# A rearranged schedule in a four-layer conditioned sequence block: front, attention loop and last steps

### Which function is being tuned?

```python
# x (2, 1024, 256), cond (2, 64); all float32
def layer0(x, t):                        # attention, then SwiGLU
    a = gamma_a(t) * rmsnorm(x) + beta_a(t)
    q, k, v = split16(a @ W_q.T), split16(a @ W_k.T), split16(a @ W_v.T)   # 16 heads of 16
    p = softmax(0.25 * einsum('bnqd,bnkd->bnqk', q, k))
    x = x + alpha_a(t) * (einsum(p, v) @ W_o.T)
    f = gamma_f(t) * rmsnorm(x) + beta_f(t)
    return x + alpha_f(t) * (silu(f @ gate.T) * (f @ hidden.T) @ out_w.T + out_b)
def layer1(x, t): return (layernorm(x) * w + b + tanh(t @ lin.T + lin_b)) * w + b
def layer2(x, t):                        # gelu gate, quantized rows, ternary down weights
    u = (x * scale(t) * rsqrt(ms(x))) @ up.T
    return act_quant(val(u) * gelu(gate(u))) @ weight_quant(down).T + x
def layer3(x, t):                        # adapter, its weights generated from t
    Wd_b = Wd + 0.1 * (t @ Wdd.T + bdd);  Wu_b = Wu + 0.1 * (t @ Wdu.T + bdu)
    return x + relu(x @ Wd_b.T + bd) @ Wu_b.T + bu
```

### Which lines change?

The turn of a unit's maxima comes after row 1 of the next unit, not row 0; a window of the loop takes exactly two rows, and turns and generated groups are issued at its head. The denominators are loaded before the maxima's rows and the stack, not at the end of a unit's list, and inverted at row 13, not 9. In the front the loads are ordered by waits, the weights come in two parts, v of the first two chunks is projected earlier, and four more staging buffers (`qk_more`) hold the parts of q and k. The rows ahead of the loop alternate with half projections. In the loop's last steps, which have no rows left, TensorE makes products that nobody reads (`hold_row`).

```diff
-            if row == 0 and u:
+            if row == 1 and u:
                 items.append(("turn", u - 1))
-            for n, after in zip(groups, (7, 12)):
+            for n, after in zip(groups, (7, 11)):
...
-        while at < len(items) and (rows < 2 or items[at][0] != "row"):
+        while at < len(items) and rows < 2:
...
+        qk_more = place("qk_more", [P, 4, 2, CH], F32R)
...
-    jobs = ([("q", c, m) for ms in ((0, 2), (1, 3)) for c in (0, 1) for m in ms]
+    jobs = ([("q", c, m) for c in (0, 1) for m in (0, 2)]
             + [("v", c, h) for c in (0, 1) for h in range(2)]
+            + [("q", c, m) for c in (0, 1) for m in (1, 3)]
...
+        def qk_slot(n):
+            return qk_sb[:, n % 4] if not 4 <= n < 8 else qk_more[:, n % 4]
... (SyncE, front)
+                load_x(0)
                 sp.dma_start(condw[:, 0:2 * D], condw_in[:, 0:2 * D]).then_inc(cond_loaded, 16)
                 sp.dma_start(cond[:], cond_in).then_inc(cond_loaded, 16)
-                sp.dma_start(w1_raw[:], w1_in).then_inc(w1_loaded, 16)
-                sp.dma_start(x_t[:, :, cs(1)], x_v[:, :, cs(1)]).then_inc(x_loaded[1], 16)
+                sp.wait_ge(x_loaded[0], 16)
+                load_x(1)
+                sp.dma_start(w1_raw[:, :, 0:D], w1_in[:, :, 0:D]).then_inc(w1_loaded[0], 16)
+                sp.wait_ge(x_loaded[1], 16)
+                sp.dma_start(w1_raw[:, :, D:], w1_in[:, :, D:]).then_inc(w1_loaded[1], 16)
+                load_x(2)
...
+                sp.wait_ge(neg_loaded, 32)
...
+                sp.wait_ge(ones_set, 6)
+                load_stack(2)
                 for n in range(2):
                     load_group(n)
-                sp.wait_ge(ones_set, 6)
-                load_stack(2)
                 load_unit(0)
... (SyncE, unit u of the loop)
                     if u:
                         store_av(u - 1)
+                    if u % 2 == 0 and u >= 2:
+                        load_denominators((u - 2) // 2)
+                    if u + 1 < UNITS:
+                        load_neg(u + 1)
                     if u % 2 == 1 and u >= 3:
                         store_denominators((u - 3) // 2)
                     if u + 1 < UNITS:
-                        load_neg(u + 1)
+                        sp.wait_ge(neg_loaded, 32 * (u + 2))
...
                         load_unit(u)
-                    if u % 2 == 0 and u >= 2:
-                        load_denominators((u - 2) // 2)
... (ScalarE)
-                    if n >= 4:
-                        act.wait_ge(qk_stored[n % 4], PARTS_INC * (n // 4))
+                    if n >= 8:
+                        act.wait_ge(qk_kept(n), PARTS_INC * (n // 4 - 1))
... (VectorE)
-                        if item[2] == 9 and item[1] >= 4 and item[1] % 2 == 0:
+                        if item[2] == 13 and item[1] >= 4 and item[1] % 2 == 0:
                             invert(item[1] // 2 - 2)
... (TensorE)
+                def hold_row(t, half):
+                    to = slice(64 * t, 64 * t + ROWS)
+                    nc.tensor.matmul(ps[:, MAX_BANK + t, :], q_st[slot_of(QUADS - 1)][to, 0:P],
+                                     k_st[slot_of(QUADS - 1)][to, 0:CH], start=True, stop=True)
                 def beside(items_now, scores_now):
                     scores_now = list(scores_now)
+                    rows = [item for item in items_now if item[0] == "row"]
                     for item in items_now:
+                        if item[0] == "turn":
+                            turn_maxima(seq[item], item[1])
+                        elif item[0] == "hyp":
+                            generate(seq[item], item[1])
+                    for place in range(4):
+                        if scores_now and place < 3:
+                            score(scores_now.pop(0))
+                        if rows:
+                            _, u, row = rows[place // 2]
+                            max_row(seq["row", u, row], u, row, place % 2)
+                        elif scores_now:
+                            hold_row(place // 2, place % 2)
                     for m in scores_now:
                         score(m)
+                def prefill(items_now, between):
+                    for item in items_now:
+                        if item[0] == "turn":
+                            turn_maxima(seq[item], item[1])
+                        else:
+                            for half in range(2):
+                                max_row(seq[item], item[1], item[2], half)
+                        for project, n, part in between[:1]:
+                            project(n, part)
+                        between = between[1:]
...
-                for n in range(12):
-                    beside(plan[0][2 * n:2 * n + 2], ())
-                    if n < 8:
-                        project_qk(8 + n)
-                    else:
-                        project_v(n - 4)
-                beside(plan[0][24:], ())
+                prefill(plan[0], [(project_qk, n, part) for n in range(8, 16) for part in range(2)]
+                        + [(project_v, n, part) for n in range(4, 8) for part in range(2)])
```

More of the change, by code:

```diff
@@ L277, in build @@
         cursor[0] = attn_at
[L278 to L279 removed]
+        q_first, k_first = place("q_st0", [P, 2 * S], F32R), place("k_st0", [P, 2 * S], F32R)
+        second_at = cursor[0]
+        q_st = [q_first, place("q_st1", [P, 2 * S], F32R), q_spare]
+        k_st = [k_first, place("k_st1", [P, 2 * S], F32R), k_spare]
         probs_at = cursor[0]
@@ L356, in build @@
         v_ready, v_copied = sem("v_ready"), sem("v_copied")
-        qk_stored = [sem(f"qk_stored{n}") for n in range(4)]
+        qk_stored = [sem(f"qk_stored{n}") for n in range(8)]
         wsum_done, wsum_ready, tern_step = sem("wsum_done"), sem("wsum_ready"), sem("tern_step")
@@ L397, in build, with bank_of, qk_kept @@
         v_jobs = [job for job in jobs if job[0] == "v"]
+        def bank_of(job):
+            return JOB_BANK[jobs.index(job)]
+        def qk_slot(n):
+            return qk_sb[:, n % 4] if not 4 <= n < 8 else qk_more[:, n % 4]
+        def qk_kept(n):
+            return qk_stored[n % 4 + (4 if 4 <= n < 8 else 0)]
         def job_free(n):
-            if n < 2:
+            if n in (0, 4, 5):
                 return None
-            if n < 6:
-                return std1_done, JOB_BANK[n] + 1
+            if n == 1:
+                return pre_done, 1
+            if n < 4:
+                return std1_done, n - 1
             before = jobs[n - 6] if n < 12 else jobs[n - 4]
-            if before[0] == "q" and before[1] < 2:
+            if before[0] == "v":
+                return v_copied, v_jobs.index(before) + 1
+            if before[1] < 2:
                 return qk_lo, q_jobs.index(before) + 1
-            if before[0] == "q":
-                return qk_copied, q_jobs.index(before) - 7
-            return v_copied, v_jobs.index(before) + 1
+            return qk_copied, q_jobs.index(before) - 7
         items = max_items()
@@ L547, in store_parts @@
                         sp.dma_start(d_qk[m // 2, part, row:row + 4 * HD, c % 2],
-                                     qk_sb[:, n % 4, part].bitcast(F32)).then_inc(
-                            qk_stored[n % 4], 16)
+                                     qk_slot(n)[:, part].bitcast(F32)).then_inc(qk_kept(n), 16)
                 def load_stack(quad):
-                    for n in range(4):
-                        sp.wait_ge(qk_stored[n], PARTS_INC * (quad // 2 + 1))
+                    for n in range(4 * (quad // 2), 4 * (quad // 2) + 4):
+                        sp.wait_ge(qk_kept(n), PARTS_INC * (1 if n < 8 else n // 4))
                     slot = slot_of(quad)
@@ L672, in _ @@
                     first_stack(n, 1)
-                for n in range(4):
+                sp.dma_start(down[:], down_in).then_inc(down_loaded, 16)
+                for n in range(12):
                     store_parts(n)
[L675 to L680, removed]
+                    if n == 8:
+                        sp.wait_ge(ones_set, 4)
+                        load_stack(1)
                 sp.wait_ge(hypc_zeroed, 1)
@@ L686, in _ @@
                     store_parts(n)
+                sp.wait_ge(neg_loaded, 32)
                 sp.wait_ge(cond_ready, 1)
-                sp.wait_ge(w_lo_done, 6)
+                sp.wait_ge(w_lo_done, 3)
                 sp.wait_ge(h_lo_done, KD * NCH - 2)
-                for n in range(4):
-                    sp.wait_ge(qk_stored[n], PARTS_INC * 4)
+                for n in range(12, 16):
+                    sp.wait_ge(qk_kept(n), PARTS_INC * 3)
+                sp.wait_ge(ones_set, 6)
+                load_stack(2)
                 for n in range(2):
                     load_group(n)
-                sp.wait_ge(ones_set, 6)
-                load_stack(2)
                 load_unit(0)
@@ L752, in low_of_qk, with set_ones @@
                     pool.wait_ge(qk_copied, n - 7)
```

(145 more changed lines are left out.)

89 lines of the change are left out of this document (42 added, 47 removed).

### What does the profiler show before the change?

The page is one execution under the profiler, slowest core; times in us unless marked ns, Lnnn a source line. Parts: engine busy times, 40 slices in busy tenths (PEclk is TensorE's granted clock), DMA queues, the critical chain, the costliest instruction groups (busy, mean ns, idle before and its releaser), DMA issues.

```text
span 872.5 us, 11056 instructions
## 1 busy us (share of the span) xinstructions
PE 767.6 (88%) x3904; PEld 425.5 (49%) x3904; DVE 563.6 (65%) x658; ACT 505.5 (58%) x845; POOL 138.8 (16%) x123
## 2 busy tenths in 40 slices
PE   8699989989699898997998888989999789887994
PEld 4576323333233333332333234877787567565772
DVE  4268657767578587675888121646566765878864
ACT  4253657757567576675777565445556564556552
POOL 6147511011110110000004001551202001100110
PEclk9889879999899899998999586999999899999998
DMA  6593623540824337143013021221000000000001
GB/s 172 167 284 129 150 45 125 112 109 22 202 72 106 68 119 143 57 126 70 9 23 104 2 67 31 64 70 48 1 1 1 1 1 1 24 1 1 25 1 48
DMA packets 41558, 61.09 MB, mean 70 GB/s; under 512 B 23328, under 2 KB 25248, under 8 KB 37984
## 3 DMA queue, kind: packets, MB, share of 16 engines
q1 hardware_dynamic: 41504, 60.39, 26.1%
HBM read 43.20 MB, written 15.34 MB: 67 GB/s over the span
## 4 chain that ended last, share of the span: by engine, by line
PE 53%; DVE 18%; SPq 7%; ACT 7%; DMA 6%; issue 5%; POOL 3%; ACTq 0%; DVEq 0%; POOLq 0%
PE ps L1605 10%; PE ps L1589 10%; DVE neg_max L1229 8%; PE ps L336 8%; PE ps L337 7%; PE ps L338 7%; DMA den<-d_l 5%; PE ps L1550 4%; SPq L563 3%; ACT probs L981 2%; PE ps L1569 2%; DVE std L1306 1%; SPq L536 1%; PE ps L1662 1%; DMA q_st<-max_parts 1%
## 5 line engine op out<-in xcount | busy, mean ns | idle before, releaser
L1229 DVE TENSOR_REDUCE neg_max<-ps 128x1 f32<-128x1024 f32 x256 | 302.0, 1218 | 92.2 <-PE ps L1550 92.2
L981 ACT ACTIVATE probs<-ps 128x512 f32<-128x512 f32 x512 | 271.7, 602 | 127.4 <-PE ps L1589 126.4
L1589 PE MATMUL ps<-q_st,k_st 50*128 50x512 f32 x384 | 156.8, 494 | 11.6 <-ACT probs L981 6.6
L1605 PE MATMUL ps<-probs,v_aug 128*17 128x512 f32 x1024 | 150.1, 661 | 0.7 <-ACT probs L981 0.7
L1550 PE MATMUL ps<-k_st,q_st 48*128 48x512 f32 x384 | 127.6, 454 | 17.7 <-DVE neg_max L1229 17.4
L1589 PEld LDWEIGHTS ps<-q_st,k_st 50*128 50x128 f32 x384 | 68.0, 202 | 152.9 <-ACT probs L981 113.0
L1550 PEld LDWEIGHTS ps<-k_st,q_st 48*128 48x128 f32 x384 | 60.4, 195 | 31.4 <-DVE neg_max L1229 28.0
L336 PE MATMUL ps<-up_hi,n_hi 128*128 128x512 f32 x128 | 56.6, 442 | 4.1 <-DVE ht L1366 4.1
L336 PE MATMUL ps<-n_hi,ffn_hi 128*128 128x512 f32 x128 | 55.4, 433 | 0.9 <-issue 0.8
L1344 DVE TENSOR_TENSOR gf<-act_sb,ps 128x512 f32<-128x512 f32 x32 | 21.9, 684 | 47.1 <-ACT act_sb L1068 46.8
L337 PE MATMUL ps<-up_hi,n_lo 128*128 128x512 f32 x128 | 52.0, 406 | 0.0
(11 more groups left out here) (187 smaller groups left out, 1154.7 us busy)
## 6 DMA issues: line engine op xcount, KB each, us to landing
hyp_w<-in_hyp SPq DMA_DIRECT2D x16, 1024.0 KB, 5.4
d_qk<-qk_sb SPq DMA_DIRECT2D x32, 256.0 KB, 2.8
q_st<-d_qk SPq DMA_DIRECT2D x30, 128.0 KB, 5.8
k_st<-d_qk SPq DMA_DIRECT2D x30, 128.0 KB, 7.8
unit_raw<-in_ffn SPq DMA_DIRECT2D x8, 384.0 KB, 7.5
x_t<-in_x SPq DMA_DIRECT2D x4, 512.0 KB, 9.2
d_o<-av_sb SPq DMA_DIRECT2D x64, 32.0 KB
d_r<-den_inv SPq DMA_DIRECT2D x32, 64.0 KB, 1.9
```

The source lines that it names most:

```text
L981: nc.scalar.activation(probs[:, score_slot(m)], ps[:, ST_BANK + m % 3, :], ACT.Exp, scale=SCALE).then_inc(exp_done, 1)
L1229: nc.vector.tensor_reduce(neg_max[:, u % 2, col:col + 1], ps[:, bank:bank + 2, :].rearrange("p h x -> p (h x)"), axis=AX.X, op=ALU.max, ne ...
L1589: nc.tensor.matmul(ps[:, ST_BANK + m % 3, :], k_st[slot][to, key:key + P], q_st[slot][to, at:at + CH], start=True, stop=True).then_inc(st_ ...
L1605: last = nc.tensor.matmul(ps[32 * j:32 * j + HD + 1, AV_BANK, :], v_aug[:, quad // NQ * KT + kt, quad % NQ * JH + j, :], probs[:, score_sl ...
```

### How long did it take before?

| | |
|---|---|
| time, median of 3 runs (lowest to highest) | 881.49 us (875.22 to 882.07) |
| the profiled execution's own time, and its span | 874.26 us, 872.5 us |
| mean granted TensorE clock | 0.921 |
| PE, DVE, ACT, POOL busy | 767.6, 563.6, 505.5, 138.8 us |
| DVE row maxima (L1229) x256 | 302.0 us, 1218 ns each |
| ACT exponentials (L981) x512 | 271.7 us, 602 ns each |

### What was expected?

The prediction took the loop's undisturbed stretches as bound by TensorE, VectorE close behind, at 2.7 us a step. Gains of 18 + 5 + 12 + 10 = 45 us from 881.5 gave about 836 us, between 820 and 856.

### Faster or slower?

Run time went down by 3.1%.

The changed kernel takes 851.47 us (848.84 to 856.2, 4 runs) against 880.81 us (875.22 to 882.07, 4 runs): a ratio of 0.9685, 95% interval 0.9625 to 0.9745. Its profiled execution took 851.67 us, with a span of 849.9 us and a mean granted clock of 0.918.

A forecast was written before the change was run, and what follows sets the result against it.

The forecast's parts named there:

- Denominators: Loop: loads issued earlier and used four rows later remove most of VectorE's 22.1 us wait in five stops; about 18 us.
- Last steps: Loop's steps without rows: unread products hold the clock, a step takes some 2.8 us, not 4.10; 12 us gained.
- Turn: Loop: the weight load's 11.8 us wait for VectorE's split maxima mostly vanishes after one more row; 5 us gained.
- Front: Before the rows: four more buffers let v fill the idle 30 to 40 us; rows begin about 10 us earlier.
- the finer alternation: Rows ahead of the loop, alternating with half projections: adds little, no size given.
- Later layers: The layers after the loop's last steps: no change in time.
- The way to be slower: Window-head turns and groups delay values and scores, ordered loads the front, unread products buy no clock: about 895 us; chance 0.03.

### Why the prediction came out, and where its steps failed

**The main cause of the measured gain is that VectorE no longer waits for the denominators.** With their load moved ahead of the maxima's rows and the stack load, their store behind the maxima's rows and the reciprocal four rows later, and nothing else changed, the kernel before went from 883.57 to 850.32 us, and none of the 22.1 us of these waits was left in its trace. That is as much as the whole change, 851.47 us. What the other parts won was lost again in the rows ahead of the loop.

**The forecast** was 836 us, 820 to 856, as a sum of 18 us for the denominators, 5 for the turn, 12 for the last steps and 10 for the front. The time lies in the range, but by luck: a term that was too small and a term with the wrong sign in part made up for each other. By the traces the loop, from its first product with v to the last row maximum, gave 40.9 us where 18 and 5 were forecast, the last steps gave 13.4 for 12, and the loop began 30.0 us later where 10 earlier was forecast.

- *Denominators, 18 us forecast: mis-sized.* VectorE's wait of 22.1 us was taken as a ceiling, less something for rows that run ahead. With the denominators' part alone the loop became 29.2 us shorter (387.2 to 358.0), more than the wait itself. TensorE restarts at half clock after each of the five stops: the products with v of the next step took 1.84 us, and 0.98 again a few steps later. The chain of the kernel before after the first stop, which ends at 179.4 us:

```profile
182.93 1.84 PE ps L1605 x8
...
190.68 0.98 PE ps L1605 x8
```

What the stops cost is seen in the work missing from the stretch that holds them, 140 to 440 us, before and with the denominators' part alone (TensorE's count of matmuls comes first in brackets):

```profile
140.00:440.00 300.00, 264.48 (x1536) 99.14 (x1539) 214.81 (x216) 199.50 (x379) 18.49 (x14) 0.94 0.39 97
...
140.00:440.00 300.00, 280.47 (x1706) 106.94 (x1699) 240.44 (x241) 220.61 (x422) 18.57 (x14) 1.00 0.40 101
```

These are 170 matmuls; at 16 a step and 2.7 us a step, 28.7 us. The forecast's own stretch of 25 us could not show this: its 43 matmuls short (106 for 149) are 7.3 us, hardly more than the longest stop (7.1 us), which lies in it, since the slow restart fell behind its end.

- *Last steps, 12 us forecast: right.* A step went from 4.10 to 2.65 us and the stage from 56.1 to 42.7. With the unread products left out the stage was 53.7 us and a step 4.10, at a clock of 0.50, and the kernel took 867.01 us. In these steps slow TensorE, not ScalarE, set the pace.
- *Turn, 5 us forecast: not settled.* Its wait for the split maxima fell from 11.8 to 2.3 us. With the turn and the generated groups put back in their old places the kernel took 868.08 us, but part of that is a wait of 6.1 us at unit 1, the loop's second, that the changed kernel lacked. Both together are worth some 8 to 12 us, by two estimates: the loop grew by 18.7 us with that wait in it, and the kernel before with the denominators' part alone has a loop 11.7 us longer than the changed one, 3.8 of it at unit 1. The turn was not run apart from the groups.
- *Front, 10 us forecast: the step that failed.* The forecast said that the rows would begin 10 us earlier and that the finer alternation "adds little". The rows began 3.1 us earlier, since ScalarE's splits and the sum over the ternary weights still stood before them. Then they took 70.0 us in place of 36.9, because the clock was 0.50 from 50 to 130 us. TensorE had stood still for 4.9 us in the wait for that sum, up to 49.1 us, and went from it straight into one row and half a projection by turns. The wait, in the changed kernel:

```profile
PE ps L1847 <- DVE wmean L1469: 4.9, 1, 4.9
```

With six unread matmuls in the wait the clock stayed at 1.00 to 80 us, the rows took 43.1 us and the kernel 836.88 us. With whole projections between pairs of rows the clock rose within 10 us, the rows took 39.4 us and the kernel 839.4 us (one run). The kernel before had a wait there too (clock 0.66 from 40 to 50 us), but v's projections came right behind it, and at 50 us it was at 1.00. The forecast looked for waits, and not for what TensorE would do after one.
- *Later layers, no change forecast: right,* 337.9 and 339.6 us.
- *The way to be slower, 895 us,* did not come: turns and groups at the head of a window did not hold up the loop, which became 40.9 us shorter; the ordered loads did not delay the first row; and the unread products did hold the clock. Its 895 us can't be worked out from its terms: 1.5 us in each of 16 units are 24 us, which on 881.5 alone would be 905.5.

That the idle TensorE falls to half clock is also what the Trainium skill says (TensorE: Matmul & The Clock Gate, section What's actually happening): the throttled state is the default and activity releases it. The trace of the changed kernel agrees on the fall (0.50 at the end of the wait of 4.9 us), and only in part on the release: TensorE was busy in 10.00 of 10 us from 60 to 70 us and stayed at 0.50.

**What became of the front's loss when it was mended.** With the wait filled by unread matmuls, the loop began 27.6 us earlier and the span shrank by 15.1. The rest went mostly into a new wait at unit 1: the load of its maxima is issued behind the stack, group and unit loads, landed after 12.17 us, and TensorE stood 9.3 us for it. In the changed kernel that wait is hidden behind the slow rows. So part of its loop's gain of 40.9 us over the kernel before, which waited 3.8 us there, is only a wait moved forward. That wait, in the kernel before:

```profile
PE ps L1589 <- DMA q_st<-max_parts: 3.8, 1, 3.8
```

### What carries over to other kernels?

Price a stop by the work missing in its stretch against an undisturbed one, not by the idle time of the engine that waits: here that was 22.1 us for 29.2, and it left out TensorE's restart at half clock. Count on to where the clock is full again. Where TensorE must stand, look at what it runs next; six unread matmuls inside a wait, off the path, were worth 14.6 us here. And when a stage is pulled forward, look for the next load in the same in-order queue: it comes to the fore, and takes back part.

### What did the runs show of the hardware?

- At 1.2 of 2.4 GHz, TensorE can be busy almost without a gap in the records for tens of microseconds and not be granted the full clock: busy 9.96 us or more of every 10 from 50 to 110 us, at 0.50 throughout. The same instructions, entered at 2.4 GHz because six unread matmuls had filled the wait before them, kept it from 50 to 80 us (33 matmuls in 10 us for 20).
- When the clock rises out of that state differs between traces with the same front: about 130 us in the changed kernel and the one without unread products, about 100 us where the denominators or the turn were put back. With it the rows ahead of the loop took 62 to 70 us. It adds some 8 us of scatter to comparisons among kernels with this front, part of it taken up again at unit 1. With one trace of each kernel it is open whether it goes by kernel or by execution: the changed kernel's four runs alone went from 848.84 us at a mean clock of 0.929 to 856.2 at 0.912.
- After each of the five stops of the kernel before TensorE's first step ran at half clock (1.84 us for 0.98), which an idle time does not show.
